# A w3 weight matrix cast to bf16 in memory during the attention, then loaded as bf16

**Trace summary.** One profiled execution on the slowest core, in us unless ns is written; L12 is line 12 of the kernel. 1 busy time (PEld: TensorE's weight loads), 2 busy tenths in 40 slices (PEclk: granted clock), 3 DMA queues, 4 the chain that ended last, 5 costly groups with the idle time before them and its releaser, 6 DMA issues.

```text
span 3109.4 us, 47964 instructions; the slowest of 8 cores (3091.0 to 3109.4 us)
## 1 busy us (share of the span) xinstructions
PE 2992.0 (96%) x18432; PEld 1714.6 (55%) x18432; DVE 1042.9 (34%) x1767; ACT 1083.7 (35%) x1868; POOL 188.5 (6%) x324
## 2 busy tenths in 40 slices
PE   5999999999999999999999879999999799999998
PEld 2543333333333356666666556666666466666665
DVE  4523453454545331103453110015552110035441
ACT  2538778778778622111111011121110021121110
POOL 1210000000000000000000000000000000000000
PEclk9999999999999999999999989999999899999999
DMA  7414332333335576666667876648668965666676
GB/s 171 116 35 80 62 62 69 68 65 68 62 71 94 107 146 110 116 114 113 124 130 145 202 146 112 117 85 148 125 134 161 213 119 110 119 112 128 126 132 157
DMA packets 103758, 355.54 MB, mean 114 GB/s; under 512 B 18416, under 2 KB 49264, under 8 KB 75888
## 3 DMA queue, kind: packets, MB, share of 16 engines
q0 software_dynamic: 46560, 268.45, 49.1%
q1 hardware_dynamic: 42384, 56.74, 6.0%
q10 hardware_dynamic: 14592, 27.27, 3.4%
HBM read 587.30 MB, written 33.55 MB: 200 GB/s over the span
## 4 chain that ended last, share of the span: by engine, by line
PE 85%; DMA 13%; DVE 1%; issue 0%; ACTq 0%; ACT 0%; POOL 0%; DVEq 0%; POOLq 0%; SPq 0%
PE PS L731 27%; PE PS L805 25%; PE PS L186 21%; DMA out<-UO 7%; PE PS L612 7%; PE PS L588 5%; DMA XO<-xT 3%; DMA Wv<-Wv 1%; DMA h_d<-HO 1%; DMA xin<-xk 1%; ACTq L75 0%; PE PS L324 0%; DVE UO L926 0%; DVE UO L922 0%; DVE st L299 0%
## 5 line engine op out<-in xcount | busy, mean ns | idle before, releaser
L600 ACT ACTIVATE eT<-PS,p 128x512 bf16<-128x512 f32 x972 | 590.6, 690 | 96.8 <-PE PS L588 96.7
L731 PE MATMUL PS<-HP,WC 128*128 128x342 bf16 (+1 forms) x3840 | 563.2, 309 | 21.7 <-DVE UO L926 20.6
L186 PE MATMUL PS<-XN,W 128*128 128x512 bf16 x2048 | 565.0, 381 | 8.0 <-DVE HO L473 7.5
L731 PEld LDWEIGHTS PS<-HP,WC 128*128 128x128 bf16 x3840 | 375.1, 98 | 206.6 <-issue 22.8
L741 ACT ACTIVATE G<-PS,cv 128x684 f32<-128x684 f32 (+1 forms) x96 | 79.4, 829 | 907.8 <-PE PS L731 644.3
L731 PE MATMUL PS<-HP,WE 128*128 128x342 bf16 (+1 forms) x2304 | 341.0, 311 | 9.6 <-DVE UO L926 9.6
L805 PE MATMUL PS<-At,BS 128*128 128x342 bf16 (+1 forms) x2304 | 345.0, 308 | 0.0
L186 PEld LDWEIGHTS PS<-XN,W 128*128 128x128 bf16 x2048 | 180.2, 98 | 282.9 <-issue 100.1
L834 ACT ACTIVATE HQ<-Rc,cv 128x342 bf16<-128x342 f32 (+1 forms) x192 | 111.4, 580 | 600.4 <-DVE Rc L827 600.4
L612 PE MATMUL PS<-eT,V 128*128 128x512 bf16 x972 | 296.8, 380 | 0.0
L731 PEld LDWEIGHTS PS<-HP,WE 128*128 128x128 bf16 x2304 | 225.9, 98 | 122.1 <-issue 10.3
(11 more groups left out here) (87 smaller groups left out, 2302.7 us busy)
## 6 DMA issues: line engine op xcount, KB each, us to landing
WC<-h2sl POOLq DMA_DIRECT2D x72, 1024.0 KB, 9.7
WC<-h1sl POOLq DMA_DIRECT2D x60, 1024.0 KB, 8.8
WE<-h1sl POOLq DMA_DIRECT2D x36, 1024.0 KB, 8.7
W<-w POOLq DMA_DIRECT2D x64, 512.0 KB, 5.6
WF<-h2sl POOLq DMA_DIRECT2D x24, 1024.0 KB, 13.6
WC<-w3sl POOLq DMA_DIRECT2D x18, 1024.0 KB, 13.1
xin<-xk SPq DMA_DIRECT2D x32, 512.0 KB, 5.9
HP<-h_d SPq DMA_DIRECT2D x16, 684.0 KB, 12.6
```

The costliest lines, as they stand in the source:

```text
L186: f = lambda e, l=l, r=r, i=i: e.matmul(o, l, r, start=(i == 0), stop=(i == last))
L600: t = bank_free[bank] = ACT.do(lambda e, bank=bank, slot=slot, h=h: e.activation(eT[slot][:, :], BK[bank], AF.Exp, bias=p2[:, h * 32 + kt: ...
L731: f = lambda e, o=o, W=W, c=c, t=t, n=n: e.matmul(o, W[:, c, :], HP[:, c, t * n:(t + 1) * n], start=(c == 0), stop=(c == 31))
```

**Old kernel.**

| what | value |
|---|---|
| time, median of 3 runs | 3136.84 us (3123.9 to 3479.9) |
| time of the profiled execution | 3110.92 us |
| its span, slowest core (all cores) | 3109.4 us (3091.0 to 3109.4) |
| PE busy; granted clock, mean | 2992.0 us (96%); 0.987 |
| DVE, ACT, POOL busy | 1042.9, 1083.7, 188.5 us |
| GpSimd's DMA queue (casting loads) | 268.45 MB, 49.1% of 16 engines' span |
| attention stretch, 237 to 1045 us: DMA share | 0.37 |
| W12 loads | 64 of 512 KB, median 5.6 us to landing |
| h1 and h2 loads into C slots | 1024 KB each, median 8.8 and 9.7 us to landing |
| w3 loads | 24 of 1024 KB, median 13.1 us (18 to C slots) and 17.3 us (6 to G slots) |
| XO loads | 24 of 340 to 342 KB, median 17.3 us (16) and 6.1 us (8) |

**Task.**

```python
xn = layernorm(x)
h = silu(tlin(xn, w1, s1)) * tlin(xn, w2, s2)   # 1024 -> 4096
h = gelu(tlin(h, h1, s1h))                      # 4096 -> 4096
h = gelu(tlin(h, h2, s2h))                      # 4096 -> 4096
ffn = tlin(h, w3, s3)                           # 4096 -> 1024
out = x + attention(xn) + ffn
```

**Patch.** A bf16 tensor `w3_d` is added in memory. In `ffn1`, after every eighth step of `hid` (`j` = 5, 13, ..., 61), GpSimd's queue is given one transfer that reads a slab of `w3sl` as f32 and writes it to `w3_d` as bf16. In `load_use`, stage 2 waits for that transfer and loads from `w3_d`, in all three passes, on the same queue into the same slots.

```diff
+    w3_d = nc.dram_tensor("w3_d", [8, 128, 32, 128], BF16, kind="Internal").ap()
...
+    l_w3 = lanes("l_w3", 8)
...
                     if tl == 1:
                         POOL.wait(tok)
                         load_w12(j + 3)
+                        if j % 8 == 5:
+                            POOL.dma(l_w3[j // 8], w3_d[j // 8], w3sl[j // 8])
                     yield WHOLE
...
     def load_use(u, *toks):
         _, stg, i, slot = uses[u]
         POOL.wait(*toks)
-        use_tok[u] = POOL.dma(l_s[slot], SLOT[slot][:, :, :], (h1sl, h2sl, w3sl)[stg][i])
+        if stg == 2:
+            POOL.wait(l_w3[i].tok())
+        use_tok[u] = POOL.dma(l_s[slot], SLOT[slot][:, :, :], (h1sl, h2sl, w3_d)[stg][i])
```

**Forecast.** The DMA queues were taken to bind the w3 layer ending each pass. Gains of 12 us from each of two passes and 4 us from the tail, 28 us, took about 3125 us to 3097 us, range 3065 to 3130.

**Effect.** The kernel now needs 1.7% less time.

| | before | changed |
|---|---|---|
| ratio of the times, 95% interval | 1 | 0.9832 (0.9803 to 0.9860) |
| time of the profiled execution | 3110.92 us | 3067.65 us |
| its span, slowest core (mean of the cores) | 3109.4 (3101.8) us | 3066.1 (3044.0) us |
| granted clock, eight cores | 0.985 to 0.991 | 0.992 to 0.998 |

The timed median of before was 3135.03 us, so the ratio is 53 us (44 to 62). The change's own median, 3272.28 us of four executions, includes two in which the cores of one die ran at a clock of 0.83 to 0.86; the ratio leaves them out, and its undisturbed executions took 3067.65 and 3083.36 us. The slowest core, which is the metric, gained less than the mean of the cores in the two profiles: 43.3 us of span against 57.8 us.

A forecast was written before the change was run, and what follows sets the result against it.

The forecast's parts named there:

- What bounds the kernel there: W3 layer ending each pass: DMA queues bind, 0.93 and 0.96 busy; the first two stretches lose about 32 and 29 us.
- The DMA time freed: W3 loads ending passes one and two: 6.2 to 3.3 us per slab, about 17 us freed in each stretch.
- Not all becomes PE time: Ends of passes one and two: HP, h1 and the output's load and store stay, so 12 us gained from each.
- The clock: End of pass one: PE's clock falls to 0.92, 108.31 us busy where 701 matmuls would take 101.6 us.
- The tail: End of pass three: only a tail is lost, its last sum waiting 5.15 us for XO; 4 us gained.
- The casts lie off the path: Attention: eight casts of 6 us or some more, one in eight steps of about 12.6 us, DMA 0.37 busy.
- The slower kernel that was feared: Attention: slow casts hold back W12 loads, 10 us stalled PE each, 80 us added, about 3180 us; slower by over 2%: 0.04.

**Why the prediction was right in direction and too small by half.**

The forecast was 28 us faster, 3097 us with a range of 3065 to 3130 us, and 0.89 for a change within 2%. Measured were 53 us (44 to 62), a ratio of 0.9832; the profiled execution took 3067.65 us instead of 3110.92. **The main cause: loaded as bf16, a w3 slab takes 3.4 us of the DMA engines instead of 6.2 us (3.5 instead of 5.8 in the last pass), where TensorE waits for what these engines bring; in the first two passes they are over 0.9 busy. The ends of the three passes lose 7.8, 3.2 and 6.9 us instead of 33.4, 27.6 and 16.9 us (mean of eight cores).** Adding short bf16 loads to give the queue its time back brought the losses to 23.6, 24.6 and 17.2 us; the casts alone, with f32 loads, moved the time by 5 us (0 to 11).

- *What bounds the kernel there: TensorE waits for VectorE's sums, these for the XO loads, these for a share of the DMA engines.* Right. The waits for the sums fell from 49.6 us in nine pieces to 20.8 us in two on the slowest cores, and from 47.9 to 8.2 us by the mean of the eight.
- *The DMA time freed: 2.9 us on six slabs, 17 us in each stretch.* About right. The slab went from 6.2 to 3.4 us, and on the slowest core of each kernel the queue wrote the same 12.7 to 12.8 MB at the end of pass one in 62.1 instead of 77.2 us, 15 us less.
- *"Not all becomes PE time": 12 us in each of two passes.* This step failed. The two passes gained 25.6 and 24.4 us. TensorE's idle time alone fell by 20.0 us in each (from 26.1 to 6.2 and from 22.0 to 2.1 us, mean of eight cores), which is more than the DMA time that was freed; the clock gave the rest. The forecast took HP, h1 and the output's round of load and store as a floor under the wait, and no row gave the step from 17 to 12 us. They were no floor: with all three still there, four of the eight cores lost nothing at the end of pass two. With the output's round taken away instead (eight buffers, same bytes), the loss of pass one fell to 16.5 us, while that of pass two rose to 38.7 us, because TensorE then waited for HP; together they went from 61.0 to 55.2 us. So the round trips and the DMA engines' time both hold TensorE, and shorter loads relieve both. Why 15 to 17 us of freed time took 20 us off the waits was not shown.
- *The clock.* The forecast had it in the loss (108.31 us of busy time where 101.6 were due) and then took no gain from it. With fewer gaps, the same 701 matmuls took 101.64 us, 6.7 us back in pass one; in pass two it was 4.9 us (the slowest cores; 5.7 and 4.4 us by the mean). The granted clock of those stretches rose from 0.92 and 0.91 to 0.95 and 0.99. The Trainium skill, page "TensorE: Matmul & The Clock Gate", section "What's actually happening", has two levels, 1.2 GHz after idleness and 2.4 GHz when busy; a piece of 64 matmuls behind a gap of 9.14 us took 12.27 us here, against 9.45 us with no gap, which agrees with a start at the lower level.
- *The tail: 4 us.* Mis-sized; it was 10.0 us. The forecast priced only the last wait for XO, 5.15 us. With eight buffers and f32 loads the tail fell by 10.4 us, so the round of load, sum, store and load was the tail's limit, and shorter w3 loads relieved it as well; with the extra bf16 loads it was back at 17.2 us.
- *The casts lie off the path.* Right, though each took 8.5 to 11.2 us of the engines by the mean of the cores in the three kernels that make them (the forecast had 6 us or some more), and 18.9 us to landing. The stores of `HO` came later for it; on the slowest core VectorE waited 16.3 us and TensorE 4.3 us. The passes began 2.2 us later by the mean, but 0.9 us earlier in the kernel with the casts and f32 loads, so that a delay from the casts is not shown. The slower kernel that was feared, 10 us of stall per cast, did not come.

**What to carry to other kernels.**

When the DMA engines are over 0.9 busy in a stretch and TensorE waits there for transfers, price a change by the DMA time that it takes off the stretch, without a discount for the transfers that stay, and add what the matmuls behind each closed gap lose to the clock. Here 15 to 17 us of DMA time freed in a pass took 20 us off the waits and 4 to 6 us off the slow matmuls, by the mean of the cores; the slowest core gained less at the end of pass one, 16 us in all. Data that is read as f32 and cast in several passes can be cast once, where the engines are idle (0.37 busy here), even if the cast itself is slow: 68 to 90 us of DMA time for eight casts went into the attention nearly free, to take some 15 us from each stretch in which TensorE waited. More buffers relieve only the round trips: alone they gave 17 us at the end of pass one and 10 us in the tail, and took 11 us at the end of pass two, where the wait moved to the next pass's input. One run with all loads issued at the start tells this.

**What the runs showed of the hardware.**

A cast from memory to memory (2.1 MB of f32 read, 1.05 MB of bf16 written) took 8.5 to 11.2 us of all 16 engines by the mean of the cores in three kernels, against 5.8 to 6.2 us for a load of the same slab with a cast into on-chip memory. A load with a cast took longer than one without for the same bytes written: 5.8 against 3.5 us in the pass where the queue held these loads alone (mean of eight cores), and 6.2 against 2.8 to 3.4 us as worked out where it also loaded h1. Whether the bytes read or the cast itself sets this was not separated, since every load with a cast also read twice the bytes.
